# Reordered attention batches, four gathers instead of eight and no filler matmuls in an expert-routed graph layer

**Trace summary.** How to read it: one execution, slowest core, us unless ns; L and a number is a source line. 1 busy time by engine, 2 the same in 40 slices (tenths; PEclk the granted TensorE clock), 3 DMA queues, 4 the chain that set the end, 5 groups by cost and what they waited for, 6 DMA issues and landing times.

```text
span 790.4 us, 22745 instructions
## 1 busy us (share of the span) xinstructions
PE 739.1 (94%) x7408; PEld 574.2 (73%) x7408; DVE 609.6 (77%) x2558; ACT 564.3 (71%) x1654; POOL 125.1 (16%) x125
## 2 busy tenths in 40 slices
PE   7799999999999999999999999987899989987948
PEld 7578888888888888888888888765565555554636
DVE  3689899999998998999999998977556657655612
ACT  3598999899899989998998998855454444442500
POOL 1101000100000010010001000826416225200000
PEclk9899999999999999999999999999999999999969
DMA  5675576566656765765666466640389979989999
GB/s 161 140 185 137 138 176 151 140 159 151 167 133 150 176 151 123 176 149 136 165 149 164 114 149 152 160 177 2 159 327 337 385 287 333 391 307 327 368 308 315
DMA packets 102262, 157.61 MB, mean 199 GB/s; under 512 B 12352, under 2 KB 65088, under 8 KB 101952
## 3 DMA queue, kind: packets, MB, share of 16 engines
q1 hardware_dynamic: 99776, 155.04, 68.6%
q10 hardware_dynamic: 2432, 1.84, 1.0%
HBM read 47.78 MB, written 41.94 MB: 114 GB/s over the span
## 4 chain that ended last, share of the span: by engine, by line
PE 81%; DMA 11%; DVE 3%; ACT 2%; SPq 2%; issue 1%; DVEq 0%
PE bank L514 15%; PE bank L466 14%; PE bank L528 8%; PE bank L501 7%; PE bank L551 7%; DMA stage<-scratch 6%; PE bank L488 6%; PE bank L695 6%; PE bank L674 5%; PE bank L663 2%; PE bank L767 2%; DMA scratch<-stage 2%; PE bank L721 2%; PE bank L542 2%; PE bank L459 2%; SPq L307 1%
## 5 line engine op out<-in xcount | busy, mean ns | idle before, releaser
L839 ACT ACTIVATE Ps<-Ps,nmax 128x256 f32<-128x256 f32 x512 | 255.6, 504 | 2.4 <-DVE nmax L1039 2.4
L1039 DVE CUSTOM_DVE_ANT_0 Ps<-bank,masks 128x256 f32<-128x256 f32 x512 | 195.9, 420 | 2.6 <-issue 1.0
L514 PE MATMUL bank<-ident,Ps 128*128 128x128 f32 x1024 | 142.1, 277 | 3.0 <-DVE PTs L1050 1.5
L514 PEld LDWEIGHTS bank<-ident,Ps 128*128 128x128 f32 x1024 | 112.9, 140 | 35.2 <-issue 24.7
L466 PE MATMUL bank<-hT,WT 128*128 128x256 f32 x512 | 118.2, 385 | 1.0 <-ACT hT L796 1.0
L501 PE MATMUL bank<-stack 128*128 128x256 f32 x512 | 106.7, 320 | 3.9 <-DMA stack<-parts 3.9
L387 POOL TENSOR_TENSOR X<-X,bob 128x512 f32 (+1 forms) x32 | 40.7, 1272 | 423.3 <-ACT hn L804 404.2
L466 PEld LDWEIGHTS bank<-hT,WT 128*128 128x128 f32 x512 | 96.6, 193 | 13.5 <-ACT WT L782 1.2
L1050 DVE COPY PTs<-bank 128x512 f32<-128x512 f32 x128 | 87.7, 685 | 16.2 <-PE bank L514 16.1
L839 ACT ACTIVATION_READ_ACCUMULATOR Ps<-Ps,nmax 128x1 f32 x512 | 98.5, 192 | 0.0
L399 POOL TENSOR_SCALAR h<-X,mv,roots 128x256 f32<-128x256 f32 x64 | 79.9, 1261 | 116.8 <-PE bank L663 81.4
(11 more groups left out here) (88 smaller groups left out, 1033.9 us busy)
## 6 DMA issues: line engine op xcount, KB each, us to landing
stack<-parts SPq DMA_DIRECT2D x508, 128.0 KB, 2.4
scratch<-stage SPq DMA_DIRECT2D x64, 512.0 KB, 4.1
stage<-scratch SPq DMA_DIRECT2D x48, 512.0 KB, 5.9
X<-in_x SPq DMA_DIRECT2D x32, 256.0 KB, 2.9
out<-X SPq DMA_DIRECT2D x32, 256.0 KB, 4.9
XRlast<-scratch SPq DMA_DIRECT2D x8, 1024.0 KB, 11.8
f1s<-in_L_ffn_f SPq DMA_DIRECT2D x1, 2048.0 KB, 7.7
f2s<-in_L_ffn_f SPq DMA_DIRECT2D x1, 2048.0 KB, 14.3
```

The source lines that it names most:

```text
L514: last = nc.tensor.transpose(PTb[h % 2][:, k * N + t * P:k * N + t * P + P], Ps[:, pr % 2, t, h % 2, k * P:k * P + P], ident[:, :])
L839: last = nc.scalar.activation(Ps[:, pr % 2, t, h, :], Ps[:, pr % 2, t, h, :], ACT.Exp, bias=nmax[:, pr % 2, t, h:h + 1], scale=-1.0, accum ...
L1039: last = nc.vector.tensor_tensor_reduce(out=Ps[:, pr % 2, t, h, :], in0=s_bank(n)[:, h * N:h * N + N], in1=masks[:, t, :], scale=1.0, scal ...
```

**Timings so far.**

| what | us |
|---|---|
| median of 3 runs (790.37 to 796.10) | 792.56 |
| the profiled execution: its own time / its span | 792.56 / 790.4 |
| busy TensorE, matmul | 739.1 (94%) |
| busy VectorE | 609.6 (77%) |
| busy ScalarE | 564.3 (71%) |
| busy GpSimd | 125.1 (16%) |
| mean granted TensorE clock | 0.982 of full speed |

**Task.**

```python
q = split_heads(h @ Wq.T + bq)          # h = layernorm(x), 8 heads of 32; k and v in the same way
scores = where(adj == 0, -inf, einsum('bhqd,bhkd->bhqk', q, k) / sqrt(32))
x = x + softmax(scores) @ v -> heads joined -> @ Wo.T + bo
grouped = layernorm(x) in groups of 16 tokens; logits = grouped . controller (64 experts) + tie
perm = (logits == max over the 16 tokens)           # each expert takes one token of each group
inner = relu(token chosen by perm . f1);  result = (inner . f2) scattered back by perm
x = x + result
```

**Change tried.** Three edits. In the attention body the calls are put in another order on all three engines: the last two transposes of batch b-1 come right after the first scores, the score blocks are spread between the projections, the transpose of h and its save by ScalarE come last in the body, and on VectorE the 12 root steps stand in the first half of the body, around and ahead of the saves of k and q, where before they stood in the second half. The eight gathers of `XRlast` become four of twice the size, with a semaphore each, and `scatter_last` waits once for two blocks. The eight matmuls on the identity between the blocks of `scatter_last` go away.

```diff
@@ -173,7 +173,7 @@
         bo_added = sem("bo_added")
         bias_ready, bias_done = sem("bias_ready"), sem("bias_done")
         root_done = sem("root_done")
-        last_in = [sem(f"last_in{i}") for i in range(CT // 2)]
+        last_in = [sem(f"last_in{i}") for i in range(4)]
         hT_ready, hT_saved = sem("hT_ready"), sem("hT_saved")
         q_ready, q_saved = sem("q_ready"), sem("q_saved")
         k_ready, k_saved = sem("k_ready"), sem("k_saved")
@@ -252,7 +252,7 @@
 
         def scatters(u):
 
-            return ((), (0, 1), (2, 3, 4), (5, 6, 7))[u]
+            return ((), (0, 1, 2), (3, 4, 5), (6, 7))[u]
 
         def region(n):
 
@@ -356,9 +356,9 @@
                 move(CHUNKS - 1, q)
             for i, m in enumerate(moved):
                 sp.wait_ge(m, CHUNKS * uses_of_slot(i) * 16)
-            for i in range(CT // 2):
-                rows = slice((CHUNKS - 1) * CG + 2 * GPT * i, (CHUNKS - 1) * CG + 2 * GPT * (i + 1))
-                sp.dma_start(XRlast[:, 2 * i:2 * i + 2, :, :].rearrange("p t j d -> p (t j) d"),
+            for i in range(4):
+                rows = slice((CHUNKS - 1) * CG + 4 * GPT * i, (CHUNKS - 1) * CG + 4 * GPT * (i + 1))
+                sp.dma_start(XRlast[:, 4 * i:4 * i + 4, :, :].rearrange("p t j d -> p (t j) d"),
                              scratch[rows, :].rearrange("(c two) (e d) -> (two e) c d", two=2, d=D))\
                     .then_inc(last_in[i], 16)
             for s in range(CT // 2):
@@ -593,48 +593,48 @@
                 first = isinstance(b, int) and b == 0
                 late = isinstance(b, int) and b >= B - 2
                 scores(b, par, 0)
+                if not first:
+                    p_transpose(prev(b), 6)
+                    p_transpose(prev(b), 7)
                 if last:
-                    pe.wait_ge(res_done, b - 1)
                     unit_transpose(0, (M[0], M[1]))
                 if not last:
                     k_project(b + 1)
+                scores(b, par, 1)
+                if not last:
                     q_project(b + 1)
-                scores(b, par, 1)
-                if not first:
-                    p_transpose(prev(b), 6)
-                    p_transpose(prev(b), 7)
                 scores(b, par, 2)
-                scores(b, par, 3)
                 if last:
                     pe.wait_ge(ctl_in, 16)
                     logits(0, M[0])
+                scores(b, par, 3)
                 if not last:
                     v_project(b + 1)
                 scores(b, par, 4)
-                scores(b, par, 5)
+                p_transpose(b, 0)
                 if not first:
                     r_transpose(prev(b), last)
-                p_transpose(b, 0)
                 p_transpose(b, 1)
                 if not first:
                     pv(prev(b), 1 - par, 1)
-                p_transpose(b, 2)
-                p_transpose(b, 3)
                 if last:
                     one_hot_transpose(0, M[0])
+                p_transpose(b, 2)
+                scores(b, par, 5)
+                p_transpose(b, 3)
                 scores(b, par, 6)
                 scores(b, par, 7)
                 if not first:
                     o_project(prev(b))
                 p_transpose(b, 4)
-                if not late:
-                    h_transpose(b + 2)
+                p_transpose(b, 5)
                 if last:
                     pe.wait_ge(perm_saved, 1)
                     pe.wait_ge(res_done, b)
                     unit_transpose(1, (M[0], M[1]))
                 pv(b, par, 0)
-                p_transpose(b, 5)
+                if not late:
+                    h_transpose(b + 2)
             batches(pe, batch)
             p_transpose(B - 1, 6)
             p_transpose(B - 1, 7)
@@ -698,7 +698,8 @@
 
             def scatter_last(s):
 
-                pe.wait_ge(last_in[s], 16)
+                if s % 2 == 0:
+                    pe.wait_ge(last_in[s // 2], 16)
                 if s > 3:
                     pe.wait_ge(fin_done, (CHUNKS - 1) * (CT // 2) + s - 3)
                 for tt in range(2):
@@ -762,9 +763,6 @@
                 experts(c)
             for s in range(CT // 2):
                 scatter_last(s)
-                if s + 1 < CT // 2:
-                    for _ in range(8):
-                        nc.tensor.matmul(bank[5][:, 0:P], ident[:, :], ident[:, :], start=True, stop=True)
 
 
         @block.scalar
@@ -876,19 +874,20 @@
                 late = isinstance(b, int) and b >= B - 2
                 if not late:
                     apply_norm(b + 2, par)
+                exps(b, 0)
+                if not last:
+                    save_k(b + 1, 1 - par)
+                if not first:
+                    save_pt(prev(b), 7)
                 if last:
                     save_h2T(0, (M[0], M[1]))
                 if not last:
-                    save_k(b + 1, 1 - par)
                     save_q(b + 1, 1 - par)
-                exps(b, 0)
-                if not first:
-                    save_pt(prev(b), 7)
                 exps(b, 1)
                 exps(b, 2)
+                exps(b, 3)
                 if not first:
                     save_rbc(prev(b))
-                exps(b, 3)
                 save_pt(b, 1)
                 exps(b, 4)
                 if not last:
@@ -898,12 +897,12 @@
                 if last:
                     save_one_hot(0, M[0])
                 exps(b, 6)
+                exps(b, 7)
+                save_pt(b, 5)
+                if last:
+                    save_h2T(1, (M[0], M[1]))
                 if not late:
                     save_hT(b + 2)
-                if last:
-                    save_h2T(1, (M[0], M[1]))
-                exps(b, 7)
-                save_pt(b, 5)
             batches(act, batch)
             save_pt(B - 1, 7)
             save_rbc(B - 1)
@@ -1049,11 +1048,9 @@
                     dve.wait_ge(pv_ready, 2 * b + h // 4 - 1)
                 nc.vector.tensor_copy(PTs[:, h, :], PTb[h % 2][:, :]).then_inc(pt_dve, 1)
 
-            def reciprocals(b, between):
+            def reciprocals(b):
                 dve.wait_ge(exp_done, b * 8 + 8)
-                mark(nc.vector.reciprocal(rsum[:, :, :], sums[:, :, :]))
-                between()
-                chain_wait()
+                link(nc.vector.reciprocal(rsum[:, :, :], sums[:, :, :]))
                 for t in range(QT):
                     last = nc.vector.tensor_scalar(
                         rexp[:, t, :].rearrange("p (h d) -> p h d", h=HEADS),
@@ -1075,13 +1072,11 @@
                     .then_inc(res_done, 1)
 
 
-            def sums_of_result(b, between=None):
+            def sums_of_result(b):
                 dve.wait_ge(res_done, b + 1)
                 nc.vector.memset(newt[:, :], 0.0)
                 for t in range(QT):
                     last = nc.vector.bn_stats(stats[:, t, :], xtile(b * QT + t))
-                    if t == 0 and between is not None:
-                        between()
                 mark(last)
 
             def keep_statistics(b):
@@ -1159,51 +1154,51 @@
                 else:
                     chain[0], chain[1] = (before if first else
                                           (b - par) * (PAIR // 2) + (before - BACK + 1 + par * BACK)), 0
+                maximum(b, 0)
                 if ahead:
                     sums_of(b + 3)
                     mean_variance(mv, 2 * QT)
-                maximum(b, 0)
+                maximum(b, 1, lambda: norm_step(0))
                 if not last:
                     save_low(b + 1, 1 - par, 1, 0)
+                    norm_step(1)
                     save_low(b + 1, 1 - par, 1, 1)
-                maximum(b, 1)
-                maximum(b, 2)
+                if not first:
+                    save_pt(prev(b), 6)
+                norm_step(2)
+                maximum(b, 2, lambda: norm_step(3))
+                if last:
+                    tied_logits(0, M[0])
+                norm_step(4)
                 if not last:
                     save_low(b + 1, 1 - par, 0, 0)
+                    norm_step(5)
                     save_low(b + 1, 1 - par, 0, 1)
-                if not first:
-                    save_pt(prev(b), 6)
-                maximum(b, 3)
+                norm_step(6)
+                maximum(b, 3, lambda: norm_step(7))
+                norm_step(8)
                 if last:
-                    tied_logits(0, M[0])
+                    group_maximum()
                 save_pt(b, 0)
                 if last:
-                    group_maximum()
-                maximum(b, 4)
-                if last:
                     one_hot(0)
+                norm_step(9)
+                maximum(b, 4, lambda: norm_step(10))
+                norm_step(11)
                 if not first:
                     normalise(prev(b))
                 maximum(b, 5)
-                norm_step(0)
-                maximum(b, 6, lambda: norm_step(1))
```

(14 more changed lines are left out.)

**After the run.** Change in run time: +1.0%.

| | before | after |
|---|---|---|
| median | 792.72 us (4 runs) | 801.46 us (4 runs, 800.70 to 802.35) |
| ratio, 95% interval | | 1.0105 (1.0073 to 1.0139) |
| span of the profiled execution | 790.4 us | 801.2 us |
| busy TensorE, matmul | 739.1 us | 729.8 us (7296 matmuls for 7408, without the fillers) |
| busy VectorE / ScalarE | 609.6 / 564.3 us | 612.3 / 567.7 us |

The change makes the kernel 8.7 us slower, by the medians. The spans of the two profiled executions differ by 10.8 us, and their traces say where. The stretches are cut at the first selection matmul (L663), the end of the last expert copy, and the end of the span; inside the attention, at the normalisations of batches 1 and 25 (one `OT` each in VectorE's timeline).

A forecast was written before the change was run, and what follows sets the result against it. The prediction took TensorE to bound the kernel in the attention. Its sum was 792.6 us plus 9 for the odd batches minus 7 at the end, so about 794 us, range 783 to 808.

The forecast's parts named there:

- TensorE bounds the attention, so it can only get longer.: Attention: TensorE is busy 200.00 of 200 us and no matmul goes away, so at best the time stays the same.
- Odd batches lose 0.6 us for a late save of q, 9 us in all.: VectorE, odd batches: about 1.2 us more ahead of saving q; half shows, 0.6 us per pair, 9 us over 15 pairs.
- Fillers of 2.05 us lie on the path, all gathers have landed by 775.42 us, so the end gains 7 us.: Kernel's end: without fillers only two blocks follow the last gather, last product at 779.4 against 787.1, counted as 7 us gained.

**Why the forecast of no change held only in part.**

The kernel was forecast at 794 us (its terms add up to 794.6), within 783 to 808, as no change that matters; it took 801.46 us where the kernel before took 792.72, a ratio of 1.0105 (1.0073 to 1.0139). The time lies in the range, but two of the three terms were wrong and a fourth was missing. The main cause of the measured outcome is twofold, and each half was measured alone. With only the new scatter lists the kernel took 797.92 us where the one before took 793.30 (ratio 1.0049): TensorE waits longer for gathers. With only the new order of the attention body it took 796.75 us (ratio 1.0047): in odd batches two copies reach TensorE late. With only the new end it took 792.02 us (0.9982, 0.9956 to 1.0008), no change that can be told from none.

- **"TensorE bounds the attention, so it can only get longer."** Right. It is busy 200 of 200 us in both, and every run with a new order took as long as the kernel before, 30.99 us for a pair of batches (an even and an odd one) in the middle of the loop, or longer.
- **"Odd batches lose 0.6 us for a late save of q, 9 us in all."** VectorE's load in odd batches was the right suspect; the place and the size of the wait were not. VectorE has too much ahead of its copies in odd batches: with three of the four statistics left out there, and nothing moved, a pair falls from 31.28 to 30.99 us and the kernel is no slower than before. But the wait is 0.29 us for a pair and not 0.6, which over the 13 pairs of the loop is about 4 us and not 9, and it shows at the projection of v (0.16 us, for the save of k) and at the transposes of head 3 (0.13 us, for a copy on ScalarE). Ahead of the save of k VectorE now has the maximum of the second score block besides two root steps; the forecast looked only at the save of q. That one is done just in time: it ends at 331.31 us of the span and the transpose of the row sums starts at 331.50. The forecast blamed the root steps ahead of it; put back to where they were, with the rest of the new order kept, they make a pair 31.95 us and the kernel 808.17 us, since ScalarE's normalisation then waits for them with the save of k behind it. With that order of the other calls, moving them forward keeps the loss small.
- **"Fillers of 2.05 us lie on the path, all gathers have landed by 775.42 us, so the end gains 7 us."** Wrong, and this is the step that failed by the most. The forecast added 18.79 us to the first issue at 756.63. But 18.79 us is the length of the DMA queue's row, which is the time to issue the eight gathers. The last one is issued at 772.5 us of the span and lands 11.8 us later, at 784.3; the landings come 3.0 us apart from the third on, and the last 27.7 us after the first issue. One block with its filler takes 2.98 us, so TensorE was only just as slow as the gathers, and the fillers filled time in which it would have waited. In the changed kernel TensorE waits instead, and two blocks at the half clock follow the last landing: 3.28 us, where 2.7 us lay between landing and last product before. With the fillers alone taken away the last gather still lands at 27.7 us. The Trainium skill, in "DMA: Bandwidth & Descriptors" (Queues, rings and completion order), says that each DMA engine takes the descriptors of a queue in ring order; the trace agrees, as the eight gathers land in the order in which they were issued, 3.0 us apart.
- **What the forecast left out: the scatter lists.** The diff changes them, and the sum had no term for them. The experts of a chunk begin with four units of four tiles, among which TensorE scatters the results of the chunk before as they are gathered back. The second unit of each chunk after the first now holds three scatters where it held two, at a time when the gathers are still landing. These units take 10.2 to 12.1 us for 8.3 to 9.9. The fourth unit, which lost a scatter, gives back 0.4 and 1.2 us in the second and third chunks; in the fourth it gives back 3.2, but there the kernel before had 3.4 us at the half clock. That it is the waiting and not the work is shown by the run with half the bytes in each gather: there the same units take 7.5 to 8.5 us, a third scatter costs 1.1 us at most, and the kernel takes 783.59 us where the one before took 791.94.

The chance of "slower by over 1%" was 0.34, of "within 1%" 0.44. The forecast of about no change came from an overrated loss of 9 us and a gain of 7 us that does not exist; that it lies within 1% of the measured time is luck of two errors and an omission that nearly cancel.

What stays open: the three parts measured alone add up to 6.8 us by their medians, and the change as a whole costs 8.7; the difference is within their spread and was not followed. The last batches were not tried alone. Three blocks of scores wait 0.15 to 0.38 us there for their stacked parts, and the last three steps from one projection of v to the next take 48.5 us where they took 46.7, with the whole change and with the new body alone. That is the likely reason for part of the 2.4 us lost between batch 25 and the first selection; another part is likely a stretch of 3.4 us at the half clock, which the run with the body alone, 0.9 us slower there, did not have.

**What to carry to other kernels.**

Where one engine is full and two others are over nine tenths busy, a new order has nothing to gain from the full engine's work, and each call brought forward can push another one back: before moving calls, list for each consumer on the full engine when its copy ends, in the heaviest iteration of the loop and not in the mean one. Judge such a loop by the time of one iteration: a TensorE that is busy all of the time in the profile can still wait in tenths of a microsecond. Read the end of a transfer from its landing, never from the length of the issuing queue's row, and ask of any "idle" work between two consumers whether what follows it had landed. And give every hunk of a diff a term in the sum, also a tuple of indices that looks like bookkeeping.

**What the runs showed of the hardware.**

The number of transfers did not matter here: 8 MB in eight gathers landed in 27.7 us (27.7 to 28.0 in the seven traces with eight) and in four gathers in 27.5 us (27.4 to 27.9 in the three with four). But the first landing, and so the first scatter, comes at 8.5 us in place of 5.5, and two blocks of scatters instead of one follow the last landing. From the first issue to the end of the span it is 33.5 to 33.8 us with eight gathers and 34.0 to 34.1 with four.

The clock: these rows are the stretch from the first gather's issue to the end of the span, before, after, and with the fillers alone taken away (busy time and instructions of TensorE's matmuls, its weight loads, VectorE, ScalarE and GpSimd, then granted clock, DMA share and GB/s).

```profile
756.60:790.40 33.80, 24.89 (x240) 18.27 (x240) 5.50 (x8) 0.00 (x0) 0.00 (x0) 0.80 0.96 311
```

```profile
767.10:801.20 34.10, 12.44 (x128) 5.04 (x128) 5.50 (x8) 0.00 (x0) 0.00 (x0) 0.65 0.95 308
```

```profile
754.70:788.20 33.50, 15.47 (x128) 4.74 (x128) 5.50 (x8) 0.00 (x0) 0.00 (x0) 0.50 0.97 314
```

With fillers the granted clock is 0.80 of full speed on average; without them it is 0.65 with four gathers and 0.50, the half clock throughout, with eight. It goes between full speed, 2.4 GHz, and half, 1.2 GHz. The scatter matmul took 379 ns at the full clock and 634 at the half. The Trainium skill, in "TensorE: Matmul & The Clock Gate" (Part 1: The HAM clock gate), describes a gate that lets half of the pulses through when the engine has been idle; the trace agrees, as TensorE sat idle for 4.0 us before the last two blocks of the kernel after and ran them at the half clock. The faster clock of the fillers bought nothing that these traces show. From the last landing to the last product it is 2.7 us in the kernel before, and 1.3 to 2.5 us in the five other traces with fillers and eight gathers; without fillers and with eight it is 2.0 us, inside that range. A block with its filler takes as long as a gather, so TensorE keeps whatever lag it has from its first blocks.
